# Rows of the last two batches kept in PSUM, small shifts moved to GpSimd, idle transposes and a new order of work

**Trace summary.** The page is one execution under the profiler, slowest core; times in us unless marked ns, Lnnn a source line. Parts: engine busy times, 40 slices in busy tenths (PEclk is TensorE's granted clock), DMA queues, the critical chain, the costliest instruction groups (busy, mean ns, idle before and its releaser), DMA issues. The chain is left out here.

```text
span 806.6 us, 14761 instructions
## 1 busy us (share of the span) xinstructions
PE 725.3 (90%) x5031; PEld 426.0 (53%) x5031; DVE 715.5 (89%) x1252; ACT 622.8 (77%) x1068; POOL 531.0 (66%) x480
## 2 busy tenths in 40 slices
PE   4799999999999999999999999999999999737545
PEld 2434454453555646475556646664647455627435
DVE  4888899999999999899989999999989997995581
ACT  5798877978898898889888889799876888345334
POOL 2043363646886888777786888677866798976153
PEclk9799999999999999999999999999999999957858
DMA  8353131512132223303412330313230301021101
GB/s 294 123 180 119 55 106 31 189 44 99 45 121 91 88 90 100 99 33 99 148 55 74 125 137 20 107 61 114 76 105 1 112 21 46 21 59 34 33 7 39
DMA packets 58650, 68.60 MB, mean 85 GB/s; under 512 B 5328, under 2 KB 35024, under 8 KB 58576
## 3 DMA queue, kind: packets, MB, share of 16 engines
q1 hardware_dynamic: 57568, 67.39, 24.6%
q10 hardware_dynamic: 1008, 0.26, 0.1%
HBM read 21.50 MB, written 12.58 MB: 42 GB/s over the span
## 5 line engine op out<-in xcount | busy, mean ns | idle before, releaser
L1430 DVE SCALAR_TENSOR_TENSOR probs<-score,cap 128x1024 f32<-128x1024 f32 x256 | 307.0, 1212 | 14.6 <-ACT score L1265 12.8
L1265 ACT ACTIVATE score<-score 128x1024 f32<-128x1024 f32 x256 | 257.3, 1015 | 44.2 <-PE score L1610 42.8
L1211 POOL TENSOR_TENSOR gathered<-gathered,scaled 128x512 f32<-128x512 f32 x112 | 160.5, 1433 | 109.9 <-DVE scaled L1455 109.4
L1610 PE MATMUL score<-query_stack,key_stack 128*128 128x512 f32 x512 | 189.8, 458 | 8.0 <-DVE probs L1430 7.5
L1218 POOL TENSOR_TENSOR ring<-ring,see_t 128x512 f32<-128x512 f32 x112 | 149.8, 1347 | 37.0 <-DVE ring L1529 37.0
L1689 PE MATMUL work<-wh,ring 128*128 128x130 f32 x1024 | 130.0, 286 | 25.9 <-ACT ring L1340 25.1
L1689 PEld LDWEIGHTS work<-wh,ring 128*128 128x128 f32 x1024 | 127.4, 201 | 31.7 <-issue 23.8
L1622 PE MATMUL ctx_ps<-probs,value 128*32 128x512 f32 x1024 | 136.0, 603 | 0.4 <-DVE probs L1430 0.4
L1631 PE MATMUL sum_ps<-probs,one_of 128*32 128x512 f32 x1024 | 134.3, 596 | 0.0
L1529 DVE SCALAR_TENSOR_TENSOR ring<-near_row,wh,to_row 128x512 f32<-128x512 f32 x128 | 120.1, 956 | 3.2 <-ACT near_row L1326 3.2
L1610 PEld LDWEIGHTS score<-query_stack,key_stack 128*128 128x128 f32 x512 | 80.5, 190 | 67.1 <-DVE probs L1430 43.5
(11 more groups left out here) (100 smaller groups left out, 884.5 us busy)
## 6 DMA issues: line engine op xcount, KB each, us to landing
key_stack<-key_parts SPq DMA_DIRECT2D x64, 256.0 KB, 2.6
query_stack<-query_parts SPq DMA_DIRECT2D x64, 256.0 KB, 2.6
x_in<-in_x SPq DMA_DIRECT2D x16, 256.0 KB, 3.2
h_kept<-x_in SPq DMA_DIRECT2D x16, 256.0 KB, 2.3
res<-h_kept SPq DMA_DIRECT2D x16, 256.0 KB, 2.7
h<-in_x SPq DMA_DIRECT2D x16, 256.0 KB, 3.2
x_kept<-res SPq DMA_DIRECT2D x16, 256.0 KB, 2.2
gat_x<-x_kept SPq DMA_DIRECT2D x32, 128.0 KB, 2.3
```

Source lines behind the costliest of these rows:

```text
L1211: nc.gpsimd.tensor_tensor(gathered[:, :, :], gathered[:, :, :], scaled[:, k % SCALED], ALU.add).then_inc(gathered_step, 1)
L1265: nc.scalar.activation(some, some, ACT.Exp, scale=DH ** -0.5).then_inc(exp_done, 1)
L1430: nc.vector.scalar_tensor_tensor(out=probs[:, step % 2, h:h + GROUP, :], in0=score[:, h:h + GROUP, :], scalar=LOW, in1=caps.broadcast_to([ ...
L1610: last = nc.tensor.matmul(score[:, head, :], key_stack[:, head, chunk * P:(chunk + 1) * P], query_stack[:, head, half * HALF:(half + 1) * ...
```

**Starting point.**

- median of 3 runs: 807.15 us
- profiled execution, its span: 808.38 us, 806.6 us
- PE, DVE, ACT, POOL busy: 725.3, 715.5, 622.8, 531.0 us
- mean granted TensorE clock: 0.958

**Task.**

```
def _L0_gnn_ref(x, adj_matrix, ...):          # 4 heads, 8 chunks of 128 keys, softmax in each chunk
    scores = clip(einsum('bhnd,bhjcd->bhnjc', q, kc) / sqrt(Dh), -10, 10)
    scores = where(mask == 0, -10, scores)
    ctx = einsum('bhnjc,bhjcd->bhnd', softmax(scores, -1), vc)
    out = ctx @ Wo.T + bo + x
    return (out - mu) * rsqrt(var + EPS) * gamma + beta

def _L1_gnn_ref(h, adj, W, a):
    Wh = einsum('bnf,fo->bno', h, W)
    e = leaky_relu((Wh @ a1)[:, :, None] + (Wh @ a2)[:, None, :], 0.2)
    attention = softmax(where(adj > 0 or eye, e, -inf), -1)
    return elu(einsum('bij,bjo->bio', attention, Wh))

h = maximum(_layernorm(x), 0);  x = x + _L0_gnn_ref(h, adj, ...)
h = maximum(_layernorm(x), 0);  x = x + _L1_gnn_ref(h, adj, W, a)
```

**Modification.** In batches 6 and 7 `to_row` and `near_row` are left in two score banks that the attention no longer needs: VectorE's `peaks` and `leaky` read them there, and ScalarE copies only `base_row`. The shift of every norm and the row shift move from VectorE to GpSimd. PE makes single transposes of the identity into an unread bank, each after a step of another engine (`keep_peak`, `keep_leaky`, `keep_gamma`, `keep_x1`), in the last two batches. All places are new.

```
+LATE = (6, 7)
+ROWS = ("to_row", "near_row")
...
 TENSOR, batch 7
+        "keep_peak": [36633, 36634, 37216, 37231, 39476, 39477, 39478, 39479],
+        "keep_leaky": [58392, 58393, 58394, 58395, 58396, 58397, 58398, 58399, 58400, 58401, 59073, 59075, 59076,
+            60995, 61813, 62034],
+        "keep_gamma": [19541, 29785],
+        "keep_x1": [21097, 29889],
...
             def rstd(s, n):
-                _, moments, spread, scale, _ = norm[s]
+                _, moments, spread, scale, to = norm[s]
                 pool.wait_ge(moments_done[s], n)
                 nc.gpsimd.tensor_tensor(spread[:, :], moments[:, :, 1], eps[:, :], ALU.add).then_inc(spread_done[s], 1)
-                pool.wait_ge(spread_done[s], n)
+                nc.gpsimd.tensor_tensor(to[:, :], moments[:, :, 0], minus_one[:, :], ALU.mult).then_inc(spread_done[s], 1)
+                pool.wait_ge(spread_done[s], 2 * n)
                 nc.gpsimd.tensor_tensor(scale[:, :], spread[:, :], minus_half[:, :], ALU.pow
                                         ).then_inc(rstd_done[s], 1)
+                pool.wait_ge(rstd_done[s], n)
+                nc.gpsimd.tensor_tensor(to[:, :], to[:, :], scale[:, :], ALU.mult).then_inc(shift_done[s], 1)
...
+                elif name == "row_shift":
+                    for n in range(len(WH_TILES)):
+                        pool.wait_ge(work_read[bank_of("wh", n, b)], count_of("wh", n, b))
+                    nc.gpsimd.tensor_tensor(low[:, 1, :], ends[:, :, 0], slopes[:, :], ALU.mult).then_inc(low_made, 1)
+                    pool.wait_ge(peak_step, b * PEAK_STEPS + CHUNKS)
+                    nc.gpsimd.tensor_tensor(peak[:, :], peak[:, :], ends[:, :, 0], ALU.add).then_inc(peak_added, 1)
+                    pool.wait_ge(peak_added, b + 1)
+                    nc.gpsimd.tensor_tensor(low[:, 0, :], peak[:, :], slopes[:, :], ALU.mult).then_inc(low_made, 1)
+                    nc.gpsimd.tensor_scalar(high[:, :], peak[:, :], 0.0, 1 - SLOPE, ALU.max, ALU.mult
+                                            ).then_inc(low_made, 1)
+                    pool.wait_ge(low_made, 3 * b + 3)
+                    nc.gpsimd.tensor_tensor(peak[:, :], high[:, :], low[:, 0, :], ALU.add).then_inc(peak_leaky, 1)
+                    pool.wait_ge(peak_leaky, b + 1)
+                    nc.gpsimd.tensor_tensor(row_shift[:, 0, :], ends[:, :, 0], peak[:, :], ALU.subtract
+                                            ).then_inc(peak_done, 1)
+                    nc.gpsimd.tensor_tensor(row_shift[:, 1, :], low[:, 1, :], peak[:, :], ALU.subtract
+                                            ).then_inc(peak_done, 1)
...
-            def shift(s, n):
-                _, moment, _, scale, to = norm[s]
-                dve.wait_ge(rstd_done[s], n)
-                nc.vector.scalar_tensor_tensor(out=to[:, :], in0=moment[:, :, 0], scalar=-1.0, in1=scale[:, :],
-                                               op0=ALU.mult, op1=ALU.mult).then_inc(shift_done[s], 1)
+            late_row = score[:, 0:2, :].rearrange("p a n -> p (a n)")
...
                     nc.vector.tensor_tensor_reduce(
-                        out=near_row[:, :], in0=to_row[:, :], in1=see[:, k, :], scale=1.0, scalar=-3e38, op0=ALU.add,
+                        out=near_row[:, :], in0=late_row if b in LATE else to_row[:, :], in1=see[:, k, :], scale=1.0, scalar=-3e38, op0=ALU.add,
                         op1=ALU.max, accum_out=peak[:, k:k + 1]).then_inc(peak_step, 1)
-                elif name == "row_shift":
...
-                    nc.vector.scalar_tensor_tensor(out=ring[:, k, :], in0=near_row[:, side], scalar=ends[:, j, 2:3],
+                    near = score[:, half, :] if b in LATE else near_row[:, side]
+                    nc.vector.scalar_tensor_tensor(out=ring[:, k, :], in0=near, scalar=ends[:, j, 2:3],
                                                    in1=to_row[:, side], op0=ALU.add, op1=ALU.max).then_inc(leaky_done, 1)
...
+            def keep_awake():
+                nc.tensor.transpose(score[:, SCORES - 1, 0:P], eye[:, :], eye[:, :])
...
                 elif name == "to_row":
+                    if b in LATE:
+                        pe.wait_ge(probs_ready, group_of(BATCHES, 0))
+                        wait(pe, leaky_done, b * 2 * CHUNKS if b - 1 in LATE else 0)
+                        to, done = score[:, k, :], late_done["to_row"]
+                    else:
+                        to, done = work[:, bank, :], work_done[bank]
...
+                elif name == "keep_leaky":
+                    pe.wait_ge(leaky_done, b * 2 * CHUNKS + k + 1)
+                    keep_awake()
```

More of the change, by code:

```diff
@@ L48 @@
[L48 to L59, removed]
@@ L85 @@
-    2: {
[L86 to L104, removed]
-    },
@@ L106 @@
-    3: {
[L107 to L125, removed]
-    },
@@ L127 @@
-    4: {
[L128 to L146, removed]
-    },
@@ L148 @@
-    5: {
[L149 to L168, removed]
-    },
@@ new lines @@
+        "turn_context": [10533, 14703],
+        "project": [11120, 17066],
+        "turn_hidden": [14821, 19913],
+        "to_row": [17657, 20355],
+        "wh": [21945, 22140, 22903],
+        "near_row": [24908, 25630],
+        "base_row": [24883, 24942],
+        "share": [26817, 26962, 27804, 28327, 31630, 31631, 32166, 32444],
+        "mask": [-12288, -5928, -5777, -5772, -4988, -2663, -1938, -1929],
+        "weights": [-5199, 207],
+    },
+    1: {
+        "scores": [-181, 85, 944, 1101, 1286, 1349, 1844, 1863, 2210, 2561, 2650, 3102, 3481, 3930, 4293, 4338, 5028,
+            5242, 5806, 6403, 6404, 7488, 7585, 8144, 8488, 8577, 8809, 9055, 9102, 9485, 10107, 10326],
+        "context": [1173, 1758, 1960, 2305, 3581, 3988, 4756, 5679, 6786, 7597, 8297, 8566, 9372, 9946, 10360, 10866],
+        "sums": [1187, 1958, 2253, 3000, 3686, 4550, 4907, 5859, 6819, 7720, 8490, 9008, 9405, 9970, 10431, 11104],
+        "turn_x": [-9407, -5175],
+        "query": [-6484, 3050],
+        "key": [-7193, -1457],
+        "value": [-2264, 2617],
+        "turn_sums": [6309, 11152],
+        "gather": [6836, 7751, 8364, 8572, 9047, 9412, 10059, 10672, 11464, 12001, 13171, 13494, 14063, 14291, 15468,
+            15667],
+        "turn_context": [11105, 16427],
+        "project": [12051, 16814],
+        "turn_hidden": [15399, 19614],
+        "to_row": [20286, 21028],
+        "wh": [23074, 23090, 23287],
+        "near_row": [24078, 26276],
+        "base_row": [24191, 25635],
+        "share": [27425, 27677, 28321, 28329, 30352, 30383, 31319, 31347],
+    },
@@ new lines @@
+    2: {
+        "scores": [1046, 1171, 1507, 1748, 2439, 2709, 2931, 3494, 3798, 3956, 4234, 4468, 4549, 4923, 5406, 5835,
+            6043, 6178, 6471, 6732, 7025, 7171, 7569, 7626, 7793, 8564, 8623, 9115, 9195, 9713, 9830, 9978],
+        "context": [2088, 2739, 3617, 3998, 4528, 5338, 6004, 6295, 6788, 7217, 7875, 8863, 9299, 9831, 10269, 10744],
+        "sums": [2387, 2927, 3686, 4022, 4886, 5628, 6120, 6543, 6843, 7470, 8230, 8874, 9635, 9837, 10513, 10940],
+        "turn_x": [-7469, -5865],
+        "query": [-3662, 4537],
+        "key": [-5345, -521],
+        "value": [-893, 3558],
+        "turn_sums": [7000, 11472],
+        "gather": [7046, 7522, 7779, 8506, 9648, 9878, 10532, 11305, 11503, 12011, 12433, 12754, 13416, 14097, 14581,
+            14647],
+        "turn_context": [11501, 16183],
+        "project": [11514, 16665],
+        "turn_hidden": [14673, 19067],
+        "to_row": [19054, 19558],
+        "wh": [22470, 23205, 23267],
+        "near_row": [23597, 24997],
+        "base_row": [23647, 23663],
+        "share": [26293, 26427, 28137, 28346, 30737, 30877, 31050, 31082],
+    },
@@ new lines @@
+    3: {
+        "scores": [1031, 1128, 1678, 1864, 1902, 1907, 2832, 2856, 3477, 3645, 3834, 4085, 4697, 4971, 4998, 5072,
+            6532, 6630, 7022, 7204, 7449, 7767, 8042, 8045, 8222, 8349, 8582, 8635, 8944, 9124, 9207, 9410],
+        "context": [1873, 2531, 2881, 3744, 4192, 5025, 5547, 6918, 7673, 7944, 8112, 8540, 8860, 9265, 9446, 9989],
+        "sums": [1887, 2672, 3115, 3759, 4805, 5235, 6201, 7070, 7701, 8037, 8127, 8581, 8905, 9289, 9566, 10021],
+        "turn_x": [-7034, -3675],
+        "query": [-3039, 4671],
+        "key": [-3167, 151],
+        "value": [248, 3646],
+        "turn_sums": [7297, 10194],
+        "gather": [7722, 7836, 8205, 8587, 8924, 9172, 9451, 9714, 10488, 10803, 11932, 12844, 12949, 13809, 14049,
+            14055],
+        "turn_context": [10126, 14834],
+        "project": [10292, 15562],
+        "turn_hidden": [14216, 19404],
+        "to_row": [19775, 20301],
+        "wh": [21791, 21938, 22798],
+        "near_row": [23300, 24854],
+        "base_row": [23626, 24696],
+        "share": [27689, 27859, 29042, 29044, 31454, 31483, 31870, 32105],
+    },
@@ new lines @@
+    4: {
+        "scores": [-138, 377, 593, 681, 917, 1481, 1610, 2439, 3020, 3223, 3327, 4087, 4329, 4428, 4453, 4478, 4670,
```

(286 more changed lines are left out.)

1068 lines of the change are left out of this document (418 added, 650 removed).

**After the run.** Change in run time: -1.1%.

The changed kernel took 798.48 us (median of 4 runs, 797.73 to 799.77) beside 807.84 us for the kernel before on the same chip: ratio 0.9885, 95% interval 0.9863 to 0.9908. That is 9.3 us less, and inside the forecast range. Its profiled execution took 797.73 us, with a span of 796.0 us.

A forecast was written before the change was run, and what follows sets the result against it. Until about 700 us PE, VectorE and ScalarE were taken as nearly full, the last 107 us as a serial chain. Gains 2 + 5 + 1.5 + 1.7 + 1.4, about 11.6 us, gave 795.5 us, range 787 to 803.

The forecast's parts named there:

- The leaky term: Leaky steps of the tail, reading near_row from a score bank, fall to about 0.7 us: 3 us in batch 7, 2 in batch 6.
- The copies: In the last 107 us, the copies of to_row (0.58 us) and near_row (0.59 us) leave the path: about 1.5 us with hand-overs.
- The clock: On batch 7's share matmuls, idle transposes hold the clock up: 1.7 us plus about 1.6 us, counted half, 1.7 us.
- The two exp ahead of the wait: In the final chain, two exp of the second half move ahead of the wait for the first share: 1.4 us.
- the 2 us from the part with attention: Until about 700 us, the new order and few small VectorE operations moved to GpSimd give perhaps 2 us.
- The row shift on GpSimd: Row shift moved from VectorE to GpSimd, taken as even: no gain or loss counted.
- The feared hold-up of VectorE by GpSimd in every batch: GpSimd's in-order row shift and norms delay VectorE about 2 us in each of eight batches: 812 us; chance of slower 0.05.

**Why the prediction was right, and where its terms were off.**

The main cause of the 9.3 us is the row that VectorE's leaky step reads from PSUM. With only the two rows left in the score banks, in the old order, the kernel took 799.33 us (ratio 0.9900), 8.1 us less than before; with everything else of the change in place but near_row copied back to SBUF it took 807.19 us (ratio 1.0005), nothing less.

The mechanism is the one forecast. A leaky step whose two large operands both lie in SBUF is stretched while GpSimd works: in the kernel before the tail's 32 steps mean 1046 ns, with single ones up to 1825 ns. With one operand in a score bank they take 716 to 751 ns. With the rows in SBUF and all hide steps of batch 7 moved to VectorE, so that GpSimd is idle, that batch's steps mean 742 ns and none takes over 750 ns. The Trainium skill, "SBUF — State Buffer", section "SBUF: two separate sides", says that VectorE with two SBUF inputs and a GpSimd operation that reads SBUF exclude each other for the whole instruction. These three numbers agree with the exclusion, and so does GpSimd's hide step, 1.59 us beside the SBUF form and 1.16 us beside the bank form. That it lasts for the whole instruction is not shown: beside three hide steps seven leaky steps took 7.42 us instead of 4.70 us, about 0.9 us more for each hide step, which takes 1.16 us undisturbed.

- The leaky term, forecast as 3 us in batch 7 and 2 us in batch 6, was somewhat small. From batch 7's first leaky step to its first share the profile fell from 13.0 to 9.6 us with the rows alone; with near_row copied back in the changed kernel it rose from 9.9 to 14.1 us. From batch 6's first leaky step to batch 7's first peak it fell from 44.2 to 40.4 us with the rows alone, to_row's copy included, and rose from 39.3 to 41.6 us with near_row copied back. Together that is 6.4 to 7.1 us instead of 5, from single profiles.
- The copies, put at 1.5 us, were over-counted. From the end of the to_row matmuls to batch 7's first peak it was 0.79 us before (750.05 to 750.84) and 0.29 us after (746.21 to 746.50), 0.5 us less. near_row's copy gave nothing: from the end of the row shift to the first leaky step it took 2.81 us before and 2.74 us after, since base_row's matmuls and copy still stand there. Two copies in a row on a chain are not worth both when another one of the same length remains beside them.
- The clock, put at half of 3.3 us, was counted on the shares of batch 7, and neither part came from the idle transposes. The first 32 share matmuls took 5.45 us before, 5.63 us in the changed kernel and 5.91 us without the transposes; the first sixteen of the changed kernel, right behind the transposes, took 3.73 us at a mean granted clock of 0.52, near the lower of its two levels (1.2 of 2.4 GHz), the next sixteen 1.79 us. The last 64 did fall, from 9.05 to 7.40 us, but as much without the transposes, and as much in the old order with all hides of batch 7 on VectorE. So these 1.65 us came for a reason that stays open. Taking the transposes out cost 2.4 us by the medians (800.85 us against 798.48 us) and 3.4 us by the ratios to the kernel before, but the intervals of the two ratios overlap (0.9905 to 0.9949 and 0.9863 to 0.9908), and no stretch of the profiles shows where it would arise.
- The two exp ahead of the wait, put at 1.4 us, gave less: from batch 7's first share to its last 64 matmuls it was 12.15 us before and 11.29 us in the changed kernel, 0.9 us, with other changes of order in it.
- The step that failed is the 2 us from the part with attention. The changed list reached the end of the attention 0.9 to 3.6 us earlier in three profiles, but batch 6's first leaky step then started 0.6 to 3.9 us later, not earlier: from the end of the attention to that step it was 32.1 to 32.8 us in the new order and 27.9 us before. In return the new order is shorter behind that step: with near_row copied, so without the main gain, it took 95.8 us from there to the end where the kernel before took 100.0 us. Gain and loss nearly cancel. New order and shifts together, without the idle transposes, took 800.85 us (0.9905 to 0.9949), and the rows alone 799.33 us (0.9874 to 0.9926): no gain over the rows can be seen in them.
- The row shift on GpSimd was about even, as taken: from the last peak to both shifts 1.94 us before (762.26 to 764.20) and 1.52 us after (757.67 to 759.19). The feared hold-up of VectorE by GpSimd in every batch, which would have ended at 812 us, did not appear: the end of the attention came earlier, not later.

So that the total came out so near, 11.6 us forecast and 9.3 us measured, is in part luck: a larger gain from the row, and 1.65 us on the last shares that came for another reason than the forecast one, made up for the over-counted copies and for the attention's 2 us. What the shifts and the new order are worth, each by itself, stays open; together they lie within the scatter of these runs.

**What to carry to other kernels.**

When VectorE and GpSimd work side by side, compare the shortest, median and longest time of one VectorE line. In this kernel an equal shortest and median with a long tail was the mark of a step stretched by its neighbour; one operand kept in PSUM, or the neighbour's work moved elsewhere, took the tail away, and moving that work is also the test that tells it from a slow operand. Count such a stretch on both engines. Before a copy is counted as saved, look for what else the next step waits for. And before a difference in the granted clock is put down to a change, look at a third kernel: between 700 and 740 us the changed kernel had 0.76 with the idle transposes, and 0.59 and 0.66 with the same transposes and near_row copied.

**What the runs showed of the hardware that was not expected.**

- The gain is two-sided: GpSimd's 128x512 hide step went from 1.59 to 1.16 us, without a change of its own, when VectorE's operand moved to PSUM.
- The stretch remains where both operands still lie in SBUF: GpSimd's hide took 2.14 us beside two hide steps of VectorE. VectorE's own hide steps of the tail mean 729 ns before, 747 ns with the rows alone and 881 ns in the changed kernel, so their rise came with the other changes and not with the rows.
- A pause of PE does not by its length fix the clock behind it. After a pause of 3.15 us the last 64 share matmuls took 9.04 us in the kernel before and with the rows alone, at a mean granted clock of 0.81; after 3.16 us, with all hides of batch 7 on VectorE, they took 7.38 us at 1.00, as they did after 1.54 us in the changed kernel. 141 and 115 ns for one matmul is the difference.
